# Feed-forward stages written anew: resident rows, batched powers, plan by partition, expert bias by a matmul

### What does this kernel compute?

```python
def _L0_ffn_ref(x, Wg, bg, We, be):
    probs = softmax(x @ Wg + bg, axis=-1)             # 256 logits per row
    idx = argmax(probs, axis=-1)
    p = take_along_axis(probs, idx[..., None], axis=-1)[..., 0]
    e_idx = idx % We.shape[0]                         # 8 experts
    h = relu(einsum('bsd,edf->besf', x, We) + be[None, :, None, :])
    return einsum('besf,bse->bsf', h, one_hot(e_idx, 8)) * p[..., None]

x = x + 0.5 * _L0_ffn_ref(_layernorm(x), Wg, bg, We, be)
x = x + _L0_attn_ref(_layernorm(x), ...)
x = x + 0.5 * _L0_ffn_ref(_layernorm(x), Wg, bg, We, be)
```

### What does the change do?

All 16 groups of x are loaded into the first 256 columns of resident rows and scattered from there; the copy of x, and the copies of mean, deviation and token number into the rows, are gone. The power is taken in five batches of 2, 2, 4, 4 and 4 groups, and statistics run up to six groups ahead. The maximum of a pair of logits is one reduction. The plan has one partition per tile. The expert bias, split into three bf16 parts, enters the product through a matmul with ones; ScalarE then reads the product from PSUM, and the factor 0.5 moves into the residual addition. That addition comes in the step of its own tile. The first twelve tile loads are issued from two queues (SyncE and ScalarE), and there are 71 tiles.

```diff
+    BATCHES = ((0, 2), (2, 4), (4, 8), (8, 12), (12, 16))
+    STATS_AT = {0: (4, 5), 1: (6, 7), 2: (8,), 3: (9,), 4: (10,), 5: (11,), 6: (12,), 7: (13,), 8: (14,), 9: (15,)}
+    SHIFT_AT = {1: 2, 5: 3, 9: 4}
...
-        x = sb("x", [P, GR, GT, D])
-        rows = sb("rows", [P, GR, GT, ROW])
+        rows = sb("rows", [P, NG_, GT, ROW])
...
+        def load_tile(eng, j):
+            row = eng.value_load(at_i[j:j + 1, 0:1], min_val=0, max_val=spare)
+            eng.dma_start(srow[:, j % RING, :], routed[bass.ds(row, P), :]).then_inc(srow_loaded[j % RING], 16)
...
+                routed_all(sp)
+                for j in range(0, RING, 2):
+                    load_tile(sp, j)
+                for j in range(RING, N):
+                    sp.wait_ge(y_ready, j - RING + 1)
+                    load_tile(sp, j)
...
+                def deviation(k):
+                    a, z = BATCHES[k]
+                    m = (z - a) * GT
+                    if k:
+                        pool.wait_ge(ln_rstd, k)
+                    pool.wait_ge(ln_aggr, z)
+                    nc.gpsimd.tensor_scalar(veps[:, 0:m].rearrange("p (g t) -> p g t", t=GT), rows[:, a:z, :, D + 1],
+                                            EPS, None, ALU.add).then_inc(ln_eps, 1)
+                    pool.wait_ge(ln_eps, k + 1)
+                    nc.gpsimd.tensor_tensor(rows[:, a:z, :, D + 1], veps[:, 0:m].rearrange("p (g t) -> p g t", t=GT),
+                                            power[:, 0:m].rearrange("p (g t) -> p g t", t=GT), ALU.pow).then_inc(ln_rstd, 1)
...
-                    nc.scalar.activation(rows[:, k, :, 0:D], x[:, k], ACT.Copy).then_inc(x_copied, 1)
...
+                pad(act, range(1, E, 2))
+                routed_all(act)
+                for j in range(1, RING, 2):
+                    load_tile(act, j)
...
-                    act.wait_ge(pre_ready, j + 1)
-                    nc.scalar.activation(act_out[:, k % SHORT, :], pre[:, k % SHORT, :], ACT.Relu,
-                                         scale=srow[:, k, D + 2:D + 3]).then_inc(act_ready, 1)
+                def expert_out(j):
+                    act.wait_ge(product_ready, j + 1)
+                    if j >= SHORT:
+                        act.wait_ge(y_ready, j - SHORT + 1)
+                    nc.scalar.activation(act_out[:, j % SHORT, :], product_ps[j % SHORT][:, 0:D], ACT.Relu,
+                                         scale=srow[:, j % RING, D + 2:D + 3]).then_inc(act_ready, 1)
...
-                        for t in range(2 * h, 2 * h + 2):
-                            last = nc.vector.max(top[:, k % 2, t, :], logits[:, (t % 2) * D:(t % 2 + 1) * D])
+                        nc.vector.tensor_reduce(top[:, n % 2, pair], logits[:].rearrange("p (t f) -> p t f", t=2),
+                                                AX_X, ALU.max).then_inc(top_step, 1)
...
-                    nc.vector.tensor_copy(expert[:], expert_i[:]).then_inc(mark_step, 1)
...
-                    nc.vector.tensor_copy(rows[:, k, :, D + 3], token[:]).then_inc(route_step, 1)
...
-                    nc.vector.tensor_copy(rows[:, k, :, D:D + 2], mv[:, k])
...
+                for n in range(NG_):
+                    for m in STATS_AT.get(n, ()):
+                        statistics(m)
+                    tops(n)
+                    mark(n)
+                    if n:
+                        route(n - 1)
+                    if n in SHIFT_AT:
+                        offset(SHIFT_AT[n])
...
-                    nc.vector.tensor_tensor(pre[:, k % SHORT, :], product_ps[k % SHORT][:, 0:D], beb[:, bass.ds(column, D)],
-                                            ALU.add).then_inc(pre_ready, 1)
...
+                def add_x(j):
+                    slot = j % SHORT
+                    if j >= SHORT:
+                        dve.wait_ge(y_stored[slot], 16 * (j // SHORT))
+                    nc.vector.tensor_copy(to_i[:, slot:slot + 1], srow[:, j % RING, D + 3:D + 4])
                     dve.wait_ge(act_ready, j + 1)
-                    nc.vector.tensor_tensor(y[:, slot, :], act_out[:, slot, :], srow[:, k, 0:D], ALU.add).then_inc(y_ready, 1)
-
-                def tile_step(i, k, first, last):
-                    if not (last and k >= RING - 4):
-                        tile_norm(*tile_at(i, k + 4), first and k < RING - 4)
-                    add_bias(i, k, first)
-                    if not (first and k < 2):
-                        add_x(*tile_at(i - 1, k + RING - 2), first)
...
+                    nc.vector.scalar_tensor_tensor(y[:, slot, :], act_out[:, slot, :], 0.5, srow[:, j % RING, 0:D],
+                                                   ALU.mult, ALU.add).then_inc(y_ready, 1)
+
+                for j in range(3):
+                    tile_norm(j)
+                for j in range(N):
+                    if j + 3 < N:
+                        tile_norm(j + 3)
+                    add_x(j)
...
+                    out = product_ps[j % SHORT][:, 0:D]
+                    nc.tensor.matmul(out, ones[0:3, :], be_rows[:, bass.ds(column, D)], start=True, stop=False)
                     for c in range(DC):
-                        last = nc.tensor.matmul(product_ps[k % SHORT][:, 0:D], sxT[:, k % SHORT, c, :], we[:, c, bass.ds(column, D)],
-                                                start=c == 0, stop=c == DC - 1)
+                        last = nc.tensor.matmul(out, sxT[:, j % SHORT, c, :], we[:, c, bass.ds(column, D)],
+                                                start=False, stop=c == DC - 1)
                     last.then_inc(product_ready, 1)
...
+                for j in range(2):
+                    tile_transposes(j)
+                for j in range(N):
+                    if j + 2 < N:
+                        tile_transposes(j + 2)
+                    product(j)
```

More of the change, by code:

```diff
@@ L183, in ffn_phase, with batch_of, pad, routed_all @@
         y_stored = sem("y_stored", SHORT)
[L184 to L216, removed]
+        ROUTE_STEPS = 5
+        def batch_of(n):
+            return [k for k, (a, z) in enumerate(BATCHES) if a <= n < z][0]
+        def pad(eng, experts):
             eng.wait_ge(plan_ready, 1)
-            for e in range(start, E, 2):
+            for e in experts:
                 row = eng.value_load(start_i[0:1, e:e + 1], min_val=0, max_val=spare - P)
                 eng.dma_start(routed[bass.ds(row, P), :], padding[:]).then_inc(padded, 16)
+        def routed_all(eng):
+            eng.wait_ge(padded, 16 * (E + 1))
+            eng.wait_ge(scattered, 16 * GT * NG_)
+            eng.wait_ge(plan_ready, 2)
+        def load_tile(eng, j):
+            row = eng.value_load(at_i[j:j + 1, 0:1], min_val=0, max_val=spare)
+            eng.dma_start(srow[:, j % RING, :], routed[bass.ds(row, P), :]).then_inc(srow_loaded[j % RING], 16)
         with nc.Block() as block:
@@ L225, in _, with load_x @@
             def _(sp):
+                def load_x(n):
+                    sp.dma_start(rows[:, n, :, 0:D], xv[n]).then_inc(x_loaded[n % XL], 16)
                 if weights:
-                    sp.dma_start(bg_row[:], weights["bg"].rearrange("(o f) -> o f", o=1)).then_inc(bg_loaded, 16)
-                for k in range(2):
-                    sp.dma_start(x[:, k], xv[k]).then_inc(x_loaded[k], 16)
+                    sp.dma_start(b_row[0:1, :], weights["bg"].rearrange("(o f) -> o f", o=1)).then_inc(b_loaded, 16)
+                    sp.dma_start(b_row[1:E + 1, :], weights["be"]).then_inc(b_loaded, 16)
@@ L230, in _ @@
+                load_x(0)
+                load_x(1)
                 if weights:
[L231 to L232 removed]
+                    sp.wait_ge(b_step, 5)
                     for part in range(3):
[L234 to L236 removed]
+                        sp.dma_start(bg_rows[part:part + 1, :], b3[0:1, part, :]).then_inc(bg_placed, 16)
@@ L237, in _ @@
+                for n in range(2, XL):
+                    load_x(n)
                 if weights:
[L238 to L241, removed]
+                    for part in range(3):
+                        sp.dma_start(be_split[part], b3[1:E + 1, part, :]).then_inc(be_placed, 16)
+                    sp.wait_ge(be_placed, 16 * 3)
+                    sp.dma_start(be_rows[:], be_split.rearrange("s e f -> s (e f)")).then_inc(be_placed, 16)
@@ L242, in _ @@
                 sp.wait_ge(made, 3)
                 sp.dma_start(routed[spare:spare + P, :], padding[:]).then_inc(padded, 16)
[L245 to L250, removed]
+                for n in range(XL, NG_):
+                    sp.wait_ge(ln_stats, n - XL + 1)
+                    load_x(n)
@@ L251, in _ @@
                 if load_next:
                     load_next(sp)
[L253 to L269, removed]
+                pad(sp, range(0, E, 2))
+                routed_all(sp)
[4 more added lines that the diff above has]
+                    load_tile(sp, j)
@@ L294, in scatter @@
                         nc.gpsimd.indirect_dma_start(
[L295 to L305, removed]
```

(235 more changed lines are left out.)

228 lines of the change are left out of this document (88 added, 140 removed).

### What did one profiled run look like?

How to read it: one execution, slowest core, us unless ns; L and a number is a source line. 1 busy time by engine, 2 the same in 40 slices (tenths; PEclk the granted TensorE clock), 3 DMA queues, 4 the chain that set the end, 5 groups by cost and what they waited for, 6 DMA issues and landing times. The chain is left out here.

```text
span 1426.2 us, 28924 instructions
## 1 busy us (share of the span) xinstructions
PE 1254.6 (88%) x8166; PEld 753.6 (53%) x8166; DVE 1089.8 (76%) x4443; ACT 792.4 (56%) x1734; POOL 713.9 (50%) x1155
## 2 busy tenths in 40 slices
PE   5984898479999999999999999999999957884995
PEld 4663675225555555555555555555554525663773
DVE  6996788257888887878878878878876727995885
ACT  5884565115555555555555555555554526883663
POOL 2776477233544543553553544444453314774775
PEclk9998899579999999999999999999999988997998
DMA  5453564075555555556555555555555222443663
GB/s 192 153 172 129 161 192 154 30 168 162 138 134 155 160 136 159 157 135 166 150 137 164 145 144 162 142 149 156 143 145 149 61 72 91 150 139 121 189 193 97
DMA packets 151007, 205.14 MB, mean 144 GB/s; under 512 B 19946, under 2 KB 125954, under 8 KB 150722
## 3 DMA queue, kind: packets, MB, share of 16 engines
q1 hardware_dynamic: 121282, 118.04, 27.2%
q0 software_dynamic: 28416, 84.19, 23.2%
q10 hardware_dynamic: 1152, 1.07, 0.2%
HBM read 82.84 MB, written 72.13 MB: 109 GB/s over the span
## 5 line engine op out<-in xcount | busy, mean ns | idle before, releaser
L1294 ACT ACTIVATE at_probs<-bank 128x512 f32<-128x512 f32 (+1 forms) x768 | 389.8, 526 | 354.5 <-PE bank L1411 353.8
L1126 DVE CUSTOM_DVE_ANT_0 at_masked<-bank,at_causal 128x128 bf16<-128x128 f32 (+3 forms) x1024 | 460.9, 482 | 104.3 <-PE bank L1395 100.4
L1014 POOL TENSOR_SCALAR_AFFINE_SELECT at_probs<-at_probs 128x256 f32<-128x256 f32 x512 | 202.6, 420 | 440.9 <-ACT at_probs L1294 439.5
L1409 PE MATMUL bank<-at_qs,at_ks_hi 97*128 97x512 f16 (+3 forms) x1024 | 310.3, 303 | 6.6 <-ACT at_probs L1294 2.5
L1411 PE MATMUL bank<-at_qs,at_ks_lo 96*128 96x512 f16 (+3 forms) x1024 | 282.2, 301 | 0.0
L1395 PE MATMUL bank<-at_ks_hi,at_qs 96*128 96x128 f16 (+3 forms) x1024 | 267.1, 303 | 5.1 <-DVE at_nmax L1126 4.5
L687 PE MATMUL bank<-ffn_we,f_sxT 128*128 x576 | 160.6, 403 | 8.5 <-issue 6.9
L1409 PEld LDWEIGHTS bank<-at_qs,at_ks_hi 97*128 97x128 f16 x1024 | 99.3, 97 | 115.8 <-issue 49.4
L294 POOL DMA_INDIRECT routed<-f_rows,f_row_i x128 | 126.6, 989 | 61.2 <-issue 37.6
L1425 PE MATMUL bank<-at_probs,at_v 128*32 128x512 f32 (+3 forms) x2048 | 152.7, 439 | 2.5 <-POOL at_probs L1014 1.4
L1411 PEld LDWEIGHTS bank<-at_qs,at_ks_lo 96*128 96x128 f16 x1024 | 101.0, 99 | 94.4 <-issue 48.5
(11 more groups left out here) (140 smaller groups left out, 2024.7 us busy)
## 6 DMA issues: line engine op xcount, KB each, us to landing
f_srow<-routed SPq DMA_DIRECT2D x144, 130.0 KB, 2.2
at_qs<-at_rot_q POOLq DMA_DIRECT2D x64, 256.0 KB, 3.3
at_ks_hi<-at_rot_k_hi POOLq DMA_DIRECT2D x64, 256.0 KB, 4.5
at_ks_lo<-at_rot_k_lo POOLq DMA_DIRECT2D x64, 256.0 KB, 4.8
f_x<-in_x SPq DMA_DIRECT2D x16, 512.0 KB, 4.0
at_x<-x SPq DMA_DIRECT2D x16, 512.0 KB, 4.8
scratch_k_hi<-at_k_hi SPq DMA_DIRECT2D x32, 256.0 KB, 2.6
scratch_k_lo<-at_k_lo SPq DMA_DIRECT2D x32, 256.0 KB, 3.0
```

Source lines behind the costliest of these rows:

```text
L1014: nc.gpsimd.affine_select(out=tiles, in_=tiles, compare_op=ALU.is_ge, fill=0.0, base=0, pattern=[[0, 2], [1, P]], channel_multiplier=-1).t ...
L1126: last = nc.vector.tensor_tensor_reduce(masked[:, (p - (p > 2)) % 2, at:at + n], bank[:, at:at + n], causal[:, T - n:T], 1.0, MASKED, ALU. ...
L1294: nc.scalar.activation(probs[:, g % 2, hq, at:at + n], SC[(s + j) % 2][:, 0:n], ACT.Exp, scale=SCALE).then_inc(probs_ready, 1)
L1409: nc.tensor.matmul(bank[:, at:at + n], ks_hi[:, slot, keys], qs[:, slot, kt * P:T], start=True, stop=False)
```

### How fast was the old version?

| what | value |
|---|---|
| median of 3 runs | 1428.77 us (1425.91 to 1432.18) |
| profiled execution, its own time | 1427.96 us |
| its span in the profile | 1426.2 us |
| busy PE / DVE / ACT / POOL | 88% / 76% / 56% / 50% |
| first feed-forward stage | 0 to about 250 us |
| second feed-forward stage | about 1165 to 1426 us |

### What did the forecast say?

TensorE's order was taken to pace the gate loop, a closed two-tile loop the tile loop at 1.5 us per tile: 12 us gained, 22 lost, so 10 us slower, 1438 us, range 1412 to 1456.

### Did it help?

Change in run time: +3.2%.

The changed kernel takes 1473.72 us (median of 4 runs, 1472.19 to 1477.22) against 1428.87 us before; the ratio is 1.0316 with a 95% interval of 1.0291 to 1.0341. It is slower by 45 us, well beyond the range that was forecast.

The account below looks back on a forecast made before the run.

Parts of the forecast that it names:

- transposes 0.33 to 0.44 us: Tile loop, TensorE: the time given to the transposes in the sum of 3.0 to 3.1 us per two tiles.
- the loop over two tiles: Tile loop: adding the residual in its own tile's step closes a loop, 3.0 to 3.1 us per two tiles, 1.5 per tile.
- the forecast 22: Both tile loops: 71 tiles at 1.5 us against 72 at 1.33, 11 us lost per stage, 22 in all.
- not 12: Both gate loops: 6 us gained per stage, 12 in all.
- 0.46 us from the normalisation to the transposes: Tile loop: the first term of the sum over two tiles, from VectorE's normalisation to TensorE's transposes.
- TensorE alone comes near 1.5 us per tile: Tile loop: TensorE's own work was said to come near the same 1.5 us per tile.
- 0.2 us was estimated for 256 columns: Tile loop, TensorE: the bias matmul's term, estimated from 0.38 us for 512 columns.
- The gate loop's 6 us per stage: Gate loop: TensorE's 0.58 us wait gained for 14 groups, 8 us, less about 2 for early groups' double statistics.
- The loads on two queues: First tile loads: splitting them was called about neutral, since ScalarE issues six before its first eviction.

### Why was the prediction wrong?

The direction and the mechanism were right, the size was not: 10 us slower was forecast, 1438 us, and 45 us slower was measured, 1473.7 us, above the range.

**The main cause of the outcome is the order on VectorE in the tile loop.** Each tile's residual addition waits for its own tile's ScalarE step, and the normalisation that feeds TensorE stands behind it. With nothing changed but the addition put back two tiles behind, the kernel took 1434.8 us: 39 of the 45 us went. With the order kept and the bias matmul taken away instead, 1462.1 us: 12 went.

**The step that failed is the term "transposes 0.33 to 0.44 us" in the loop over two tiles.** The prediction summed normalise to transpose, transposes, bias matmul, product, ScalarE and addition to 3.0 to 3.1 us, 1.5 us per tile. In most of the changed kernel's two loops one step in two is just that, 1.52 us. The other is 2.06 us, so that two tiles take 3.58 us, because from the transposes to the bias matmul it takes not 0.35 but 0.88 us. Between the two stands TensorE's load of a register with the expert's column. While TensorE has work in hand, the load hides behind it: with the addition two tiles behind, where TensorE hardly waits, the bias matmul follows by 0.31 or 0.32 us in all steps but one. In a step in which it has just waited for VectorE, the load shows. With only that load moved ahead of the wait, all steps took about 1.55 us and the kernel 1441.2 us, near the 1438 that the sum had given. How near is in part luck, since the tile loops lost 29 us in that run and not the forecast 22, and the rest gained 16 and not 12. But the closed loop alone cost about what was forecast, and 33 us, most of the miss, came from the load that it laid bare, over 71 tiles in each of two stages. Why the load doesn't run during TensorE's wait was not tried.

The Trainium skill says on the page "DMA: Bandwidth & Descriptors", section "Latency and other measured facts", that a `tensor_load` has a floor of about 600 ns. If the load here is that instruction, which no run shows, the trace comes near that figure from below: where the load shows, the gap is longer by 0.88 - 0.35 = 0.53 us. The same skill's "Perfetto Trace Analysis", section "Sequencer Loop", says that engine instructions are pushed into a queue while control instructions start executing in ucode; that fits a cost that no row of the profile names and that the waits call "issue", but no run here shows what the sequencer does.

The trace of the kernel before held the warning. In the four places of its tile loops where TensorE had run dry, for 0.75 to 1.28 us, the product followed the transposes by 0.83 us, where it mostly followed by 0.2 to 0.4. The prediction took the 0.46 us from the normalisation to the transposes from such a place. Its 0.33 us for the transposes is the gap in steps that ran full, and its 0.44 us is how long the transposes themselves lasted, not the time until the product started.

**That TensorE alone comes near 1.5 us per tile** held: with the loop opened a tile took 1.51 us and TensorE's starts followed at 1.49 us without a wait. The bias matmul's share of it was right too: 0.2 us was estimated for 256 columns, and the product starts 0.21 us after it. With the loop open and no bias matmul the kernel took 1418.0 us in its one run, so in an open loop the matmul costs 17 us over both stages, 0.12 us per tile. Those are not paid for by the VectorE addition it replaces: with neither of them a tile took 1.39 us, no less than the 1.34 to 1.35 us of the kernel before, which went at GpSimd's pace, one combine each 1.28 us plus stalls.

**The gate loop's 6 us per stage** came in part. The forecast counted TensorE's 0.58 us of waiting as gained in 14 groups, 8 us, less 2 us for the statistics of the early groups. The copy on ScalarE is gone and with it TensorE's wait, and the scatters of a stage span 99.5 us in place of 105.2, so the 6 us are there. That they are 6 is luck: a group gained 0.8 us (6.16 in place of 6.97), and once per stage VectorE's wait for a power of four groups, with a group's statistics behind it and a lower granted clock after it, held the loop up by 5.2 us, which the forecast did not have. And the last scatter comes only 3.1 and 2.8 us earlier, mostly because the first batch takes the power of two groups before the first normalisation may start: in the first stage the first gate matmul stands at 18.41 us, where it stood at 15.39. **The loads on two queues** were called neutral. From the last scatter to the first combine the new start, of which they are a part, is 3.8 us shorter in the first stage and 1.8 in the second; which part of it did so was not tried.

Put together: 39 us from the order on VectorE, 17 from the bias matmul once that loop is open, and about 9 us gained by everything else (1418.0 us, from one run, against 1426.8) make the 45 to 47 us measured.

### What carries over to other kernels?

When an operation moves from two tiles behind into its own tile's step, write down the ring of waits that it closes, divide its length by the number of tiles that fit in it, and add to it all that an engine does unseen between two of its rows, such as a register load: a term read from a stretch where that engine was never idle leaves those out. Read the term where the engine had just waited. And work taken off an engine that another one outpaces (the bias on VectorE, behind GpSimd's combine) bought nothing here, while the same work put on TensorE, which was nearly as full, cost 17 us, somewhat over half of the 0.21 us per tile, 30 us in all, that its rows show.

### What did the runs show of the hardware?

A power on GpSimd grows with its columns: 1.04 us for 128x4, 1.69 for 128x8 and 2.95 for 128x16. Taken for four groups at a time it therefore saves only about 0.3 us per group (2.95 / 4 = 0.74 against 1.04), and while it runs the scatters stand still, as GpSimd's timeline of the kernel after shows:

```profile
87.91 2.95 POOL L252 TENSOR_TENSOR f_rows<-f_veps,f_power 128x16 f32<-128x16 f32 x1
91.04 1.11 POOL L258 DMA_INDIRECT routed<-f_rows,f_row_i  x1 [0.18 <-issue]
```

TensorE's busy share doesn't tell the pace of the loop. By stretch (engines PE, PEld, DVE, ACT, POOL with their instructions, the granted clock, DMA share and GB/s), from 190 to 210 us, the kernel before comes first and the kernel after second: 17.72 and 17.03 us busy on TensorE, at a granted clock of 1.00 in both, for steps of 1.34 and 1.80 us. From 170 to 230 us the mean is 18.68 and 17.33 of 20 us, 7% less for a step that is a third longer.

```profile
190.00:210.00 20.00, 17.72 (x86) 13.66 (x87) 17.40 (x61) 12.62 (x30) 14.61 (x16) 1.00 0.62 192
```

```profile
190.00:210.00 20.00, 17.03 (x78) 10.93 (x77) 9.52 (x35) 8.24 (x23) 10.79 (x11) 1.00 0.46 142
```
